# Graph attention on one core: the last two tiles aggregated one by one, the flag ahead of the last outputs, the maxima spread by a product

### What is the reference?

```python
h = relu(layernorm(x))
e = leaky_relu(einsum('bid,bjd->bij', h * a0, h), 0.2)
alpha = softmax(where(adj == 1, e, -9e15), axis=-1)    # codes 2, 3, 4 select a1, a2, a3
out = x + matmul(alpha, h)
```

### What does the change do?

The aggregation of tile 62 stands in its own step, and that of tile 63 after it, where both were added block by block in one step. `decide` moves ahead of the last `left_part`. `finish_last` is cut in two functions by bank, and the last bank's two outputs come after the lane maximum of the flag. The maxima are spread by a matmul whose stationary operand is the broadcast column, against the identity, where a copy on VectorE wrote the broadcast and TensorE transposed it. The shift is computed in its negated form, with one operation less.

```diff
@@ -538,8 +536,9 @@
 
                 def spread_max(b):
 
-                    eng.wait_ge(wide_ready, b + 2)
-                    eng.transpose(left[:, N - P:N], wide[:, :], ident[:, :]).then_inc(spread, 1)
+                    eng.wait_ge(lane_max_ready, b + 1)
+                    eng.matmul(left[:, N - P:N], lane_max[:, 0:1].to_broadcast([P, P]), ident[:, :], start=True,
+                               stop=True).then_inc(spread, 1)
 
                 def score(i):
                     c, k = i // PIECES, i % PIECES
@@ -611,7 +610,6 @@
 
                     await_products(G - 1)
                     for i in range(T):
-                        add_block(G - 2, i)
                         ins = add_block(G - 1, i)
                         if i in (2, 5):
                             ins.then_inc(acc_ready, 1)
@@ -646,9 +644,9 @@
                     if n is not None:
                         if n % T == 0:
                             add_seed(n // T)
-                        if n < G - 2:
+                        if n < G - 1:
                             aggregate(n)
-                        elif n == G - 1:
+                        else:
                             aggregate_last()
                     if r in (4, 5) and c + 1 < B:
                         turn_h(c + 1, r - 4)
@@ -857,28 +855,24 @@
 
                 def batch_max(b):
                     eng.wait_ge(leaky_ready, (b + 1) * PIECES)
+                    eng.wait_ge(spread, b + 1)
                     eng.tensor_reduce(lane_max[:, :], row_max[:, b % 2], AX_X, ALU.max).then_inc(lane_max_ready, 1)
-                    eng.wait_ge(lane_max_ready, b + 1)
-                    eng.wait_ge(spread, b + 1)
-                    eng.tensor_copy(wide[:, :], lane_max[:, 0:1].to_broadcast([P, P])).then_inc(wide_ready, 1)
 
                 def batch_shift(b):
 
                     eng.wait_ge(spread, b + 2)
-                    eng.tensor_reduce(top[:, :], left[:, N - P:N], AX_X, ALU.max).then_inc(top_ready, 1)
+                    eng.tensor_reduce(top[:, :], left[:, N - P:N], AX_X, ALU.max, negate=True).then_inc(top_ready, 1)
                     eng.wait_ge(top_ready, b + 1)
                     eng.wait_ge(room_ready, 3)
-                    eng.tensor_scalar(e_shift[:, b:b + 1], top[:, :], -TOP, lowest[:, 0:1], ALU.add, ALU.max).then_inc(e_shift_ready, 1)
-                    eng.wait_ge(e_shift_ready, b + 1)
-                    eng.tensor_scalar(neg_shift[:, b:b + 1], e_shift[:, b:b + 1], -1.0, None, ALU.mult).then_inc(neg_shift_ready, 1)
+                    eng.tensor_scalar(neg_shift[:, b:b + 1], top[:, :], TOP, neg_lowest[:, 0:1], ALU.add, ALU.min).then_inc(neg_shift_ready, 1)
 
                 def find_room():
                     eng.wait_ge(spread, 1)
                     eng.tensor_reduce(largest_a[:, :], left[:, 0:P], AX_X, ALU.max).then_inc(room_ready, 1)
                     eng.wait_ge(room_ready, 1)
-                    eng.tensor_scalar(room[:, :], largest_a[:, :], -LEAST_PER_A, BOTTOM, ALU.mult, ALU.add).then_inc(room_ready, 1)
+                    eng.tensor_scalar(neg_room[:, :], largest_a[:, :], LEAST_PER_A, -BOTTOM, ALU.mult, ALU.add).then_inc(room_ready, 1)
                     eng.wait_ge(room_ready, 2)
-                    eng.tensor_scalar(lowest[:, :], room[:, :], 0.0, None, ALU.min).then_inc(room_ready, 1)
+                    eng.tensor_scalar(neg_lowest[:, :], neg_room[:, :], 0.0, None, ALU.max).then_inc(room_ready, 1)
 
                 def right_part(n):
                     b, t = n // T, n % T
@@ -906,20 +900,20 @@
                     eng.wait_ge(evicted, 3 * b + 3)
                     eng.reciprocal(inv[:, b], agg_sb[:, :, D]).then_inc(inv_ready, 1)
 
-                def finish_last():
+                def invert_last(k):
+                    lo, n = BANKS[k][0], len(BANKS[k])
+                    if k < 2:
+                        eng.wait_ge(acc_ready, 2 * (B - 1) + k + 1)
+                    else:
+                        eng.wait_ge(agg_done, G)
+                    eng.reciprocal(inv[:, B - 1, lo:lo + n], acc_rows(k, n)[:, :, D]).then_inc(inv_ready, 1)
+
+                def finish_last(k):
                     b = B - 1
-                    eng.wait_ge(stored, 16 * b)
-                    for k, tiles in enumerate(BANKS):
-                        lo, n = tiles[0], len(tiles)
-                        if k < 2:
-                            eng.wait_ge(acc_ready, 2 * b + k + 1)
-                        else:
-                            eng.wait_ge(agg_done, G - 1)
-                        eng.reciprocal(inv[:, b, lo:lo + n], acc_rows(k, n)[:, :, D]).then_inc(inv_ready, 1)
-                        eng.wait_ge(inv_ready, b + k + 1)
-                        for t in tiles:
-                            eng.scalar_tensor_tensor(o_sb[:, t], acc_block(t, D), inv[:, b, t:t + 1], x_sb[:, b % XS, t],
-                                                     op0=ALU.mult, op1=ALU.add).then_inc(o_ready, 1)
+                    eng.wait_ge(inv_ready, b + k + 1)
+                    for t in BANKS[k]:
+                        eng.scalar_tensor_tensor(o_sb[:, t], acc_block(t, D), inv[:, b, t:t + 1], x_sb[:, b % XS, t],
+                                                 op0=ALU.mult, op1=ALU.add).then_inc(o_ready, 1)
 
                 def decide():
                     eng.wait_ge(other_a_loaded, 48)
@@ -929,10 +923,10 @@
                     eng.tensor_scalar(odd[:, :], odd[:, :], 0.0, None, ALU.not_equal).then_inc(odd_ready, 1)
                     eng.wait_ge(odd_ready, HT * B + 2)
                     eng.tensor_reduce(lanes[:, 0:1], odd[:, :], AX_X, ALU.max).then_inc(lanes_ready, 1)
-                    eng.wait_ge(e_shift_ready, B)
-                    eng.tensor_reduce(top[:, :], e_shift[:, :], AX_X, ALU.max).then_inc(top_ready, 1)
+                    eng.wait_ge(neg_shift_ready, B)
+                    eng.tensor_reduce(top[:, :], neg_shift[:, :], AX_X, ALU.min).then_inc(top_ready, 1)
                     eng.wait_ge(top_ready, B + 1)
-                    eng.tensor_scalar(lanes[:, 1:2], top[:, :], room[:, 0:1], None, ALU.subtract).then_inc(lanes_ready, 1)
+                    eng.tensor_scalar(lanes[:, 1:2], neg_room[:, :], top[:, 0:1], None, ALU.subtract).then_inc(lanes_ready, 1)
 
                 def decide_sums():
                     eng.wait_ge(inv_ready, B + 2)
@@ -945,6 +939,7 @@
                                       ALU.max).then_inc(lanes_ready, 1)
                     eng.wait_ge(lanes_ready, 3)
                     eng.tensor_reduce(lane[:, :], lanes[:, :], AX_X, ALU.max).then_inc(lane_ready, 1)
+                    finish_last(2)
                     eng.wait_ge(lanes_turned, 1)
                     eng.tensor_reduce(all_lanes[:, :], turn[0:1, 0:P], AX_X, ALU.max).then_inc(all_lanes_ready, 1)
                     eng.wait_ge(all_lanes_ready, 1)
@@ -995,6 +990,8 @@
                         leaky_scores(pieces(s)[1])
                     if r in (5, 6) and c + 1 < B:
                         split_hT(c + 1, r - 5, turn[:, :])
+                    if s == G + 8:
+                        decide()
                     n = at_step(s, LEFT_LAG)
                     if n is not None and n % T:
                         left_part(n)
@@ -1009,9 +1006,11 @@
                         statistics(c + 2, range(HT + 2, T))
                     if r == 2 and s >= LAG + T:
                         invert((s - LAG) // T - 1)
-                    if s == G + 8:
-                        decide()
-                finish_last()
+                eng.wait_ge(stored, 16 * (B - 1))
+                for k in range(2):
+                    invert_last(k)
+                    finish_last(k)
+                invert_last(2)
                 decide_sums()
 
                 eng.wait_ge(flag_ready, 1)
```

More of the change, by code:

```diff
@@ L122, in build @@
         largest_a = sb("largest_a", [P, 1])
-        room = sb("room", [P, 1])
+        neg_room = sb("neg_room", [P, 1])
         wide = sb("wide", [P, P])
@@ L149, in build @@
         top = sb("top", [P, 1])
-        lowest = sb("lowest", [P, 1])
-        e_shift = sb("e_shift", [P, B])
+        neg_lowest = sb("neg_lowest", [P, 1])
         neg_shift = sb("neg_shift", [P, B])
@@ L214, in build @@
         top_ready = sem("top_ready")
-        e_shift_ready = sem("e_shift_ready")
         neg_shift_ready = sem("neg_shift_ready")
```

### What does the profiler show before the change?

The page is one execution under the profiler, slowest core; times in us unless marked ns, Lnnn a source line. Parts: engine busy times, 40 slices in busy tenths (PEclk is TensorE's granted clock), DMA queues, the critical chain, the costliest instruction groups (busy, mean ns, idle before and its releaser), DMA issues.

```text
span 251.6 us, 5169 instructions
## 1 busy us (share of the span) xinstructions
PE 224.5 (89%) x1714; PEld 208.5 (83%) x1714; DVE 207.0 (82%) x517; ACT 164.2 (65%) x266; POOL 141.3 (56%) x188
## 2 busy tenths in 40 slices
PE   7775489899879999899989999899999999999960
PEld 7663279898769999799979898889999999999950
DVE  3657797976998899988998899889978989779681
ACT  2888974777785886697686768687687755181000
POOL 3899499126767649466756666666556373402400
PEclk9999569999999999999999999999999999999996
DMA  6999999999989969976999789986996563200212
GB/s 185 402 336 259 244 365 265 302 239 254 217 109 297 151 179 261 225 239 194 241 268 270 196 134 267 249 163 209 218 235 212 204 146 64 85 3 0 84 34 59
DMA packets 60813, 50.71 MB, mean 202 GB/s; under 512 B 36208, under 2 KB 52592, under 8 KB 60784
## 3 DMA queue, kind: packets, MB, share of 16 engines
q1 hardware_dynamic: 60784, 50.35, 81.7%
HBM read 37.75 MB, written 4.19 MB: 167 GB/s over the span
## 4 chain that ended last, share of the span: by engine, by line
PE 65%; DVE 18%; ACT 7%; issue 6%; POOL 1%; DMA 1%; ACTq 0%
PE acc L594 37%; PE scores L557 14%; PE left L573 9%; DVE e_sb L855 4%; DVE pm L891 4%; PE acc L588 3%; DVE odd L902 3%; DVE pm L896 2%; ACT below L730 2%; DVE stats L835 2%; PE turn L531 2%; DMA x_sb<-in_x 1%; ACT h_sb L708 1%; DVE mv L840 1%; ACT hT_hi L714 1%
## 5 line engine op out<-in xcount | busy, mean ns | idle before, releaser
L594 PE MATMUL acc<-h_sb,pm 128*128 128x129 f32 x1024 | 125.2, 276 | 1.6 <-DVE pm L896 1.3
L594 PEld LDWEIGHTS acc<-h_sb,pm 128*128 128x128 f32 x1024 | 119.5, 192 | 4.1 <-issue 4.0
L730 ACT ACTIVATE below<-scores 128x512 f32<-128x512 f32 x68 | 40.5, 597 | 46.0 <-PE scores L557 44.3
L405 POOL TENSOR_SCALAR w<-adj_sb 128x1024 int8<-128x1024 uint32 x44 | 47.4, 1083 | 36.4 <-DVE pm L891 33.0
L855 DVE CUSTOM_DVE_ANT_0 e_sb<-scores,below 128x512 f32<-128x512 f32 x68 | 46.6, 686 | 21.6 <-ACT below L730 21.4
L891 DVE TENSOR_TENSOR pm<-w_t,e_sb 128x1024 f32<-128x1024 int8 (+3 forms) x64 | 59.8, 936 | 1.9 <-ACT e_sb L735 1.7
L735 ACT ACTIVATE e_sb<-e_sb,neg_shift 128x1024 f32<-128x1024 f32 (+1 forms) x40 | 42.0, 1057 | 9.9 <-DVE neg_shift L873 9.9
L557 PE MATMUL scores<-hT_lo,haT_hi 128*128 128x512 f32 (+3 forms) x90 | 36.3, 404 | 6.3 <-ACT haT_lo L722 5.5
L896 DVE TENSOR_TENSOR pm<-w_t,left 128x128 f32<-128x128 int8 (+6 forms) x56 | 38.1, 681 | 2.7 <-PE left L573 2.5
L573 PE MATMUL left<-ident,e_sb 128*128 128x128 f32 x224 | 34.3, 275 | 5.8 <-DVE pm L896 5.7
L573 PEld LDWEIGHTS left<-ident,e_sb 128*128 128x128 f32 x224 | 26.2, 141 | 12.4 <-issue 10.1
(11 more groups left out here) (84 smaller groups left out, 226.6 us busy)
## 6 DMA issues: line engine op xcount, KB each, us to landing
adj_sb<-in_adj SPq DMA_DIRECT2D x32, 1024.0 KB, 6.2
x_sb<-in_x SPq DMA_DIRECT2D x7, 512.0 KB, 5.5
out<-o_sb SPq DMA_DIRECT2D x7, 512.0 KB, 3.8
w_t<-w SPq DMA_TRANSPOSE x64, 5.6
x_sb<-in_x SPq DMA_DIRECT2D x2, 256.0 KB, 3.1
out<-o_sb SPq DMA_DIRECT2D x2, 192.0 KB, 2.1
out<-o_sb SPq DMA_DIRECT2D x1, 128.0 KB, 1.8
a_col<-in_L_gnn_a SPq DMA_DIRECT2D x4, 0.5 KB, 5.8
```

The source lines that it names most:

```text
L405: eng.tensor_scalar(codes_of, adj_of, 1.0, 0.0, ALU.mult, ALU.add).then_inc(packed, 1)
L594: return eng.matmul(acc_block(i), pm[:, n % PS, i * P:(i + 1) * P], h_sb[:, n // T % HS, n % T, 0:D + 1], start=False, stop=(n % T == T - ...
L730: nc.scalar.activation(below[:, i % RS], score_bank(i), ACT.Relu, scale=SLOPE - 1.0).then_inc(below_ready, 1)
```

### How fast was the old version?

| | before |
|---|---|
| median of three runs | 254.03 us (253.78 to 256.13) |
| the profiled execution, own time | 253.75 us |
| its span | 251.6 us |
| TensorE (PE) busy | 224.5 us, 89% |
| VectorE (DVE) busy | 207.0 us, 82% |
| ScalarE (ACT) busy | 164.2 us, 65% |
| GpSimd (POOL) busy | 141.3 us, 56% |
| chain that ended last | PE 65%, DVE 18%, ACT 7%, issue 6% |

### What happened to the run time?

The edit saved 0.74% of the run time.

The changed kernel took 253.18 us, the median of 20 executions, against 254.34 us for the kernel before in the same series. The ratio of the times is 0.9926, with a 95% interval of 0.9904 to 0.9947: 0.7% faster, about 1.9 us (1.3 to 2.4). Faster by 0.7% lies within the 1% that was held most likely, but the forecast had the sign the other way, and its reason for that was wrong.

The account below looks back on a forecast made before the run. It took TensorE to bound the second half, through its chain of matmul groups, with VectorE taking over at the end. 254.03 + 0.6 (end) + 0.75 (middle) - 0.75 (start-up) = 254.6 us, 8 in 10 between 253.1 and 255.9.

Parts of the forecast that it names:

- the sign: Whole kernel: 254.6 us against 254.03, slightly slower; within 1% 0.85, faster by over 1% 0.08, slower by over 1% 0.07.
- the end follows the last store: End of the kernel: the last output ends 0.6 us later, the store follows it, and the kernel's end comes 0.6 us later.
- from 245.3 to about 247.1, already after the flag's 246.87: End, kernel before: the last store took 1.8 us to land, later than the flag, so the store was taken to set the end.
- The prediction's rival: VectorE holds first-half batch boundaries; 0.5 us returns at each of five, flag sets the end: 251.2 us; faster by over 1% 0.08.
- the rest of the sum: Terms besides end and boundaries, from 254.03 us: +0.75 us for the spread by a product, -0.75 us for the start-up.
- The flag's own gain: End of the kernel: the flag comes about 0.5 us earlier, its spread hidden behind the last two outputs.
- about 0.3 us: Last two tiles, VectorE: first reciprocal some 0.1 us earlier, then running back to back saves another 0.2 us.
- the first reciprocal: VectorE at the end: starts only some 0.1 us earlier, since six blocks of tile 63 must still follow tile 62.
- The middle: Seven batches: spreading the maximum by a product adds 0.11 us each, +0.75 us; VectorE's freed time brings TensorE nothing.
- The price of the product: Spread of the maximum in TensorE's chain: two instructions instead of a 0.11 us transpose, +0.11 us for each of seven batches.
- TensorE waits for neither there: Middle: the dropped copy and negation free VectorE by about 0.6 us a batch, but TensorE waits for neither.
- The start-up: Start of the kernel, where TensorE has gaps: ScalarE waits for the shift, so some 0.5 to 0.8 us may return.

### Why was the prediction wrong about the sign?

**The main cause: the end of this kernel follows the flag, and the flag came 1.1 us earlier.** The prediction said that the end follows the last store, which would leave 0.6 us later because the flag's operations now stand ahead of the last two outputs. The store did leave a little later, 0.14 us counted from the end of the last tile's transposes. But behind the flag every engine loads it and branches past the general version, and TensorE, whose branch takes 3.7 to 3.8 us, drains last; from the flag's end to the span's end it is 4.7 us before and 4.8 us after. The queue that waits for the store is through 3.3 us ahead of the end before, 2.2 us after. Holding the flag back by 1.16 us, with the store left alone, moved the end by 1.17 us and brought the time back to that of the kernel before (ratio 1.0001, 0.9963 to 1.0039). The new end alone, with the old maxima and shift, gave 0.9924 (0.9876 to 0.9973), as much as the whole change (0.9926). The failed step is the comparison "from 245.3 to about 247.1, already after the flag's 246.87": it set two events side by side and left out what follows each. The profile had the warning: the span ended 4.5 us after that store had landed.

The prediction's rival, 251.2 us, had the flag setting the end, and that half of it was right; its other half, 0.5 us at each of five batch boundaries, was not. Its terms, 0.5 us for the flag and five times 0.5, give 251.0 us with the rest of the sum kept.

What sets the length of the stretch behind the flag is open. In two of the eight profiles, both with the old end, TensorE's branch took only 3.35 and 3.38 us; there VectorE drained last, and the stretch was still 4.6 and 4.7 us.

The Trainium skill's page "Runtime: NRT & Kernel Launch", in its section on instruction fetch, says that a taken branch whose target lies outside the window held by the sequencer must fetch it first. This trace agrees in part. In the kernel before, four packets of the instruction queues, 0.04 MB, moved 0.9 to 1.3 us after TensorE's branch had begun, and none in the last 2.3 us ahead of its drain; what that time goes to is not shown.

**The flag's own gain was forecast at 0.5 us and measured at 1.1 us.** The order of the last operations gave 0.45 us: with the outputs put back ahead of the flag it ended 6.97 us after the last transposes, not 6.52. The remaining 0.65 us came from adding the last two tiles one by one, where the prediction had about 0.3 us; whether its 0.5 us for the flag holds these 0.3 us it doesn't say. The mis-sized term is the first reciprocal: forecast some 0.1 us earlier, it started 2.56 us after the last transposes instead of 2.94 us, 0.38 us earlier. (Ahead of it stand three blocks of tile 63, six instructions, where the prediction speaks of six blocks.) What it left out is the start of the aggregation: after its wait of 1.27 us TensorE's first 24 instructions took 2.93 us, while 22 that followed without a wait took 2.47 us, so at the same rate (0.112 us each) the wait cost a further 0.24 us in addition to the idle time itself. Most of it is overlap: without a wait, the first matmul starts 0.17 us before the transposes ahead of it end (238.01 against 238.18 us).

**The middle was forecast as a loss of 0.75 us and was a gain of 0.38 us over its last five boundaries.** The price of the product was right: 0.11 us more for each batch, which is also the difference between the kernel with the shorter shift alone and the one with shift and product. What failed is "TensorE waits for neither there". It did wait for VectorE's product ahead of the last tile of each batch: the weight loads idled 0.44 us and began 0.12 us after that product. The operation that the shift lost brought the product forward, and the loads then idled 0.25 us, again 0.12 us behind the product; that is worth 0.19 us a boundary, and the product that spreads the maximum takes 0.11 us of it back. Over these boundaries the shorter shift alone brought 0.92 us, with the spread by a product 0.36 us. The dropped copy brought nothing there: at the boundary compared, VectorE only waited longer for the next scores, 1.48 us instead of 0.94 us.

On the price of the product, the Trainium skill's page "FP8 and Floating Point Precision" (TensorE precision notes) counts four passes for true FP32; 128 columns in four passes at 2.4 GHz would be 0.21 us, an estimate. This trace agrees: it has 0.22 us in two instructions, in a stretch with a granted clock of 1.00, the level of 2.4 GHz.

**The start-up was forecast to return 0.5 to 0.8 us.** In the profile of the changed kernel the first exponential starts 0.4 us earlier, 0.07 us of which comes from a load. That depends on when the codes of the adjacency arrive. In the kernel with the spread by a product and the shorter shift alone the first exponential started as early (24.02 us, 23.99 us with the whole change), but the transfer of the codes landed at 30.35 us, the first tile's product started at 30.47 us instead of 29.05 us, and nothing came back; that kernel's ratio is 1.001 (0.9966 to 1.0055).

The sum of what the traces show is 1.04 us at the end and 0.38 us at five boundaries, 1.4 us of a measured 1.9 us (1.3 to 2.4). Where the other 0.5 us lies is open; up to the third batch the profiles of the eight kernels differ by more than that. In the measured times the gain of the middle does not show: the product and the shift alone gave a ratio of 1.001, the new end alone 0.9924.

### What carries over to other kernels?

When two things end a kernel, add to each what still follows it, branches and drains as well, and check the sum against the span: a span that ends 4.5 us after the last store says that the store doesn't end it. An idle time of 0.04 us in the chain can stand for a wait of a quarter of a microsecond, because TensorE's groups otherwise overlap; so look at the weight loads too, and compare a group's time in the chain with that of the same group elsewhere. Two halves of one change can work against each other: here the shorter shift gave 0.19 us a batch and the product took 0.11 us of it.

### What did the runs show of the hardware?

TensorE's branch past the unused general version took between 3.3 and 4.0 us in the eight profiles, while the other engines' branches took 45 to 72 ns; VectorE nevertheless drained only 3.2 to 3.8 us after its branch had begun. Which of the two drained last differed: VectorE in the two profiles with TensorE's shortest branches, 3.35 and 3.38 us.

The last store, 128 KB, landed after 1.8 us in the seven profiles in which it was issued before the flag was read, and after 3.8 us in the one run in which it was issued when the engines branched, at 247.5 us. What slowed it was not tested.

In a running stream, a group of float32 matmul instructions starts before the one ahead of it has ended: by 0.17 us at the last tile of the changed kernel. A group whose weights come late loses some or all of that overlap. 16 instructions then show 2.02 us in the chain of waits instead of 1.79 us, and 24 show 2.93 us instead of 2.69 us (24 times 0.112 us). Without the overlap the difference is small: from the first start to the last end, 16 instructions took 2.02 us where the weight loads had waited and 1.95 us where they hadn't.
